# Four graph layers: normalised outputs written straight into the kept array, and the layers' loop written out

## What was changed

`normalise` writes its result into the group's place in `x_all` for the first and second layer norm; the third is written in place as before. The function `keep` and its two semaphores are gone, and those who waited for them wait for the normalised output. TensorE takes its two transposes of these outputs from `x_all`. The hardware loop over steps 6 to 15 is replaced by written-out steps, on every engine.

```diff
-        def run_layers(engine, steps):
-            for t in range(LAGS + 1):
-                steps(t, [0 <= t - lag < GROUPS for lag in range(LAGS + 1)])
-            with engine.Fori(LAGS + 1, GROUPS) as t:
-                steps(t, [True] * (LAGS + 1))
-            for t in range(GROUPS, GROUPS + LAGS - 1):
+        def run_layers(steps):
+            for t in range(GROUPS + 4):
                 steps(t, [0 <= t - lag < GROUPS for lag in range(LAGS + 1)])
...
-                transposes(0, y0).then_inc(s_x1t, 1)
+                transposes(0, cols(x_all, q)).then_inc(s_x1t, 1)
...
-                transposes(5, y1).then_inc(s_x2t, 1)
+                transposes(5, cols(x_all, q)).then_inc(s_x2t, 1)
...
-            def normalise(k, y, q, done):
+            def normalise(k, y, q, done, keep=False):
                 act.wait_ge(s_rs[k], q + 1)
                 for g in range(G):
-                    last = nc.scalar.activation(y[:, g, :], y[:, g, :], ACT.Identity, bias=lnrs[k][:, 1, g:g + 1],
+                    kept = x_all[:, bass.ds(q * G + g, 1), :].rearrange("p g n -> p (g n)")
+                    last = nc.scalar.activation(kept if keep else y[:, g, :], y[:, g, :], ACT.Identity, bias=lnrs[k][:, 1, g:g + 1],
                                                 scale=lnrs[k][:, 0, g:g + 1])
                 last.then_inc(done, 1)
-
-            def keep(y, q, ready, done):
-                act.wait_ge(ready, q + 1)
-                nc.scalar.activation(cols(x_all, q), y[:, :, :], ACT.Copy).then_inc(done, 1)
...
             def l1_relu(q):
                 act.wait_ge(s_mh, q + 1)
                 act.wait_ge(s_x2t, q)
-                act.wait_ge(s_x2k, q)
+                act.wait_ge(s_x2, q)
...
-                if on[1]: normalise(0, y0, t - 1, s_x1)
+                if on[1]: normalise(0, y0, t - 1, s_x1, True)
...
-                if on[3]: normalise(1, y1, t - 3, s_x2)
-                if on[3]: keep(y1, t - 3, s_x2, s_x2k)
-                if on[1]: keep(y0, t - 1, s_x1, s_x1k)
+                if on[3]: normalise(1, y1, t - 3, s_x2, True)
...
             def l1_residual(q):
-                pool.wait_ge(s_x1k, q + 1)
+                pool.wait_ge(s_x1, q + 1)
...
             def l2_bias(q):
-                pool.wait_ge(s_x2k, q + 1)
+                pool.wait_ge(s_x2, q + 1)
...
             def l0_sum(q):
-                dve.wait_ge(s_x1k, q)
+                dve.wait_ge(s_x1, q)
```

More of the change, by code:

```diff
@@ L151, in graph_layers_kernel @@
         s_x1 = sem("x1_ready")
-        s_x1k = sem("x1_kept")
         s_x1t = sem("x1T_in_psum")
@@ L169, in graph_layers_kernel @@
         s_x2 = sem("x2_ready")
-        s_x2k = sem("x2_kept")
         s_x2t = sem("x2T_in_psum")
@@ L416, in layers @@
                 if on[1]: l0_x1T(t - 1)
-            run_layers(pe, layers)
+            run_layers(layers)
             def edge_chunks(b, chunks, first):
@@ L556, in layers @@
                 if on[0]: l0_proj(t)
-                if on[3]: normalise(1, y1, t - 3, s_x2)
-                if on[3]: keep(y1, t - 3, s_x2, s_x2k)
-                if on[1]: keep(y0, t - 1, s_x1, s_x1k)
+                if on[3]: normalise(1, y1, t - 3, s_x2, True)
                 if on[3]: l1_x2T(t - 3)
                 if on[1]: l0_x1T(t - 1)
-            run_layers(act, layers)
+            run_layers(layers)
             def relu(n, h):
@@ L666, in layers @@
                 if on[0]: degree(t)
-            run_layers(pool, layers)
+            run_layers(layers)
             def sums(b, h, first):
@@ L883, in layers @@
                 if on[2]: l1_attention(t - 2)
-            run_layers(dve, layers)
+            run_layers(layers)
             def reduce(g, c):
```

## What the kernel has to compute

```python
x = _layernorm(x + _L0_gnn_ref(x, adj, adj, W, b))       # relu([x, (adj^T x)/degree] W^T + b)
x = _layernorm(x + _L1_gnn_ref(x, adj, W, a))            # attention: softmax(leaky(s_i + s_j)) h + adj h
x = _layernorm(x + _L2_gnn_ref(x, adj, weight, bias))    # d^-1/2 (adj + I) d^-1/2 (x weight) + bias
x = _layernorm(x + _L3_gnn_ref(x, adj, W1, b1, W2, b2, gamma, beta))
# L3, for every pair (i, j): layernorm(relu(hi[i] + hj[j] + b1) W2 + b2), then a sum over j weighted by adj
```

## The kernel as it stood

| what | value |
|---|---|
| time, median of 3 (lowest, highest) | 3124.96 us (3124.66, 3125.5) |
| the profiled execution: own time, span | 3125.98 us, 3124.2 us |
| busy over the whole span: PE, DVE, ACT, POOL | 84%, 93%, 93%, 91% |
| 150 to 200 us (layers, hardware loop): PE, DVE, ACT, POOL busy | 43.79, 43.77, 44.72, 22.76 us of 50 |
| granted TensorE clock in 150 to 200, 270 to 290, 290 to 310 us | 1.00, 0.96, 0.84 |

### Profiler output for the unedited kernel

The page is one execution under the profiler, slowest core; times in us unless marked ns, Lnnn a source line. Parts: engine busy times, 40 slices in busy tenths (PEclk is TensorE's granted clock), DMA queues, the critical chain, the costliest instruction groups (busy, mean ns, idle before and its releaser), DMA issues.

```text
span 3124.2 us, 85052 instructions
## 1 busy us (share of the span) xinstructions
PE 2611.4 (84%) x19651; PEld 2392.1 (77%) x19986; DVE 2892.8 (93%) x10504; ACT 2912.5 (93%) x10915; POOL 2834.4 (91%) x2330
## 2 busy tenths in 40 slices
PE   5887888888888888888888888888888888888887
PEld 4775777777777777777777777777778777777776
DVE  5886799999999999999999999999999999999999
ACT  4987899999999999999999999999999999999998
POOL 2444899999999999999999999999999999999997
PEclk9999899999999999999999999999999999999999
DMA  3220000000000000000000000000000000000000
GB/s 96 85 81 21 1 2 1 2 2 2 2 1 2 2 2 2 1 2 2 2 2 1 2 2 2 2 1 2 2 2 1 2 2 2 2 1 2 2 2 3
DMA packets 53341, 26.41 MB, mean 8 GB/s; under 512 B 2624, under 2 KB 53312, under 8 KB 53312
## 3 DMA queue, kind: packets, MB, share of 16 engines
q1 hardware_dynamic: 53312, 26.09, 3.0%
HBM read 21.89 MB, written 4.19 MB: 8 GB/s over the span
## 4 chain that ended last, share of the span: by engine, by line
DVE 30%; PE 27%; issue 18%; POOL 16%; ACT 5%; DVEq 2%; POOLq 1%; DMA 0%; SPq 0%; ACTq 0%
DVE acc L942 23%; PE psum L432 19%; POOL sq L691 16%; PE psum L429 5%; DVE fin L896 3%; ACT y L462 2%; DVE ss L891 2%; DVEq L939 2%; DVE rs L919 1%; ACT att L499 1%; PE psum L287 1%; POOLq L674 1%; PE psum L374 1%; POOLq L697 0%; POOL hid L674 0%
## 5 line engine op out<-in xcount | busy, mean ns | idle before, releaser
L432 PEld LDWEIGHTS psum<-w2c,hid 128*128 128x128 f32 x16384 | 2161.8, 192 | 55.6
L432 PE MATMUL psum<-w2c,hid 128*128 128x128 f32 x16384 | 2160.8, 275 | 20.5 <-issue 0.4
L942 DVE SCALAR_TENSOR_TENSOR acc<-psum,wt,acc 128x128 f32<-128x128 f32 x8064 | 2147.1, 334 | 0.0
L674 POOL TENSOR_TENSOR hid<-aT_all,bT_all 128x1024 f32 (+1 forms) x1024 | 1943.1, 1898 | 26.5 <-issue 20.6
L567 ACT ACTIVATE hid<-hid 128x1024 f32<-128x1024 f32 x1024 | 1106.7, 1081 | 0.0
L580 ACT ACTIVATE junk<-psum 128x128 f32<-128x128 f32 x4096 | 1063.8, 298 | 0.3 <-PE psum L432 0.3
L429 PE MATMUL psum<-bias,ones 128*128 128x512 bf16 x1727 | 662.4, 384 | 401.9 <-DVE acc L942 399.6
L580 ACT ACTIVATION_READ_ACCUMULATOR junk<-psum 128x1 f32 x4096 | 940.9, 231 | 0.0
L691 POOL TENSOR_TENSOR sq<-sq 128x512 f32<-128x512 f32 x512 | 655.3, 1280 | 3.1 <-ACT sq L575 3.0
L429 PEld LDWEIGHTS psum<-bias,ones 128*128 128x128 bf16 x2048 | 196.9, 96 | 534.9 <-DVE acc L942 515.4
L575 ACT ACTIVATE sq<-psum 128x1024 f32<-128x1024 f32 x512 | 518.7, 1013 | 8.9 <-PE psum L432 2.9
(11 more groups left out here) (112 smaller groups left out, 1095.4 us busy)
## 6 DMA issues: line engine op xcount, KB each, us to landing
xq<-in_x_dram SPq DMA_DIRECT2D x16, 256.0 KB, 2.9
adjq<-in_adj_dram SPq DMA_DIRECT2D x16, 256.0 KB, 2.8
x_all<-in_x_dram SPq DMA_DIRECT2D x16, 256.0 KB, 3.4
adj_all<-in_adj_dram SPq DMA_DIRECT2D x16, 256.0 KB, 3.7
adjr<-in_adj_dram SPq DMA_DIRECT2D x16, 256.0 KB, 2.8
out_dram<-x_all SPq DMA_DIRECT2D x64, 64.0 KB, 1.5
w_sb<-in_L_gnn_W_dram SPq DMA_DIRECT2D x1, 128.0 KB, 2.0
e_w_sb<-in_L_gnn_W_dram SPq DMA_DIRECT2D x1, 128.0 KB, 2.3
```

Of the source, the lines that this page charges most:

```text
L432: last = nc.tensor.matmul(z_of(c, k * BANK + m), hid[:, piece % HR, (k * BANK + m) % PIECE, :], w2c[:, :], start=False, stop=(m == BANK - ...
L674: nc.gpsimd.tensor_tensor(hid[:, h % HR, :, :], aT_all[:, bass.ds(b, 1), :].to_broadcast([P, PIECE, P]), bT_all[:, bass.ds(b, 1), h * PIEC ...
L942: nc.vector.scalar_tensor_tensor(out=a, in0=z_of(c, m), scalar=wt[:, slot, m:m + 1], in1=before, op0=ALU.mult, op1=ALU.add).then_inc(s_acc, 1)
```

## Timing with the edit

The kernel now needs 3.6% more time.

| | before | after |
|---|---|---|
| time, median | 3124.81 us (3124.05 to 3125.5, 4 runs) | 3236.44 us (3234.6 to 3240.86, 4 runs) |
| ratio, 95% interval | | 1.0359 (1.0341 to 1.0377) |
| span of the profiled execution | 3124.2 us | 3232.8 us |
| VectorE's first product of the fourth layer starts | 335.9 us | 326.4 us |
| one turn of the fourth layer's loop (one graph) | 43.53 us | 45.48 us |

The account below looks back on a forecast made before the run. The prediction took the chain of waits through ScalarE to bound the first 300 us. Ten loop steps gaining 4.0 us and steps 4, 5 and 16 gaining 0.9 us took 4.9 us off 3124.96: 3120.0 us, range 3115.5 to 3124.0.

Parts of the forecast that it names:

- The chain of waits: In the first 300 us, it returns to ScalarE in every step; a loop step takes 16.21 us.
- the pair of copies: Two ScalarE copies per step, 1.15 us together; only 0.35 us exposed, of which 0.30 us is gained per step.
- The hardware loop over the layers' steps: The loop's turn in the layers, removed by writing steps out: 0.10 us gained in each of ten loop steps.
- The sum for the layers: Ten loop steps gain 4.0 us, steps 4, 5 and 16 gain 0.9 us: together 4.9 us, 0.16%.
- The fourth layer's 2800 us: The part of the kernel after the layers, claimed to stay unchanged at 2800 us.
- The strongest way to a slower end: TensorE's clock falls one step sooner in emptying steps: some 8 us lost, 3128 us; slower by over 0.2% got 0.06.

## Looking back

### Why the prediction was wrong

The kernel became 111.6 us slower (3124.81 to 3236.44 us), and the forecast was 3120.0 us with a range of 3115.5 to 3124.0. The main cause is the place of VectorE's loop over graphs in its instruction stream. Writing out the layers' steps put 535 more instructions ahead of that loop (1192 instead of 657). From there each jump back to the loop's head leaves VectorE idle for 2.60 us, 61 times, 158.3 us in all, and a turn takes 45.48 instead of 43.53 us.

That it is the place, and not the amount of instructions or what the layers leave behind, is shown from both sides. With 40 trivial instructions put ahead of everything in the changed kernel it took 3116.31 us; with 5 it took 3235.65 us. With 28 such instructions in the old kernel, nothing else touched, it took 3240.29 us. With VectorE's layers' loop alone put back in the changed kernel it took 3116.73 us. The runs with 5 and with 28 are one run each; the kernel before stayed between 3122.02 and 3128.51 us in 19 runs beside them.

The prediction's steps, in its order:

- The chain of waits comes back to ScalarE in every step of the layers. Right: the step shrank when ScalarE's copies went, and the chain still runs through its normalise.
- Of the pair of copies, 1.15 us long, only 0.35 us is exposed, as the next copy waits for TensorE's transposes anyway. Right in kind and nearly in size: that copy (x2T) now starts 0.44 us sooner after the normalise (0.75 instead of 1.19 us), and ScalarE idles 0.75 us where the copies stood. The sum took 0.30 us of it per step; with the steps written out, taking the copies away shortened a step from 15.85 to 15.53 us, by 0.32 us.
- The hardware loop over the layers' steps costs 0.10 us per step, from a written-out step of 16.11 us against 16.21 in the loop. Wrong: a step was measured from ScalarE's second normalise to the next one, and the stretch of 16.11 us, from 93.48 to 109.59 us, begins with the last part of step 5, but nearly all of it is step 6, the loop's first. The stretch before it, 93.48 - 77.62 = 15.86 us, was the written-out step. It was in the chain of the kernel before, and it gives 0.35 us. With the steps written out and the copies kept, a step takes 15.85 us.
- The sum for the layers, 4.9 us. Too small by the trace: a step takes 15.53 instead of 16.21 us, 0.68 us less and not 0.40, and the chain through them is 7.1 us shorter. In time, the changed kernel with the 40 instructions ahead, which has no stall, is at a ratio of 0.9982 (0.9972 to 0.9991) to the kernel before, which is 5.6 us (2.8 to 8.7); the two medians are 7.4 us apart. The 4.9 us lie inside that interval, so the time alone doesn't tell the two sums apart.
- The fourth layer's 2800 us stay as they are. This is the step that failed. Its instructions did stay the same, but VectorE's were moved, and the loop lost 118.8 us by it: 61 turns of 45.48 instead of 43.53 us. The forecast put this term at nothing, as if it didn't matter where in an engine's program a loop stands.
- The strongest way to a slower end was TensorE's granted clock in the emptying steps. It was the wrong rival. The clock did fall a little sooner (0.76 against 0.84 from 290 to 310 us), but it was back sooner too (0.91 against 0.67 from 310 to 330 us), and the fourth layer's first product still started 9.5 us earlier. In the fourth layer it was 0.98 instead of 1.00 from 600 to 2600 us, but with 40 instructions put ahead it is 1.00 again, so it came with the stall, in which TensorE waits longer for VectorE's sums (451.0 us in all instead of 399.6).

The mechanism behind the place is seen in q14, the DMA queue through which VectorE's instructions are fetched. The changed kernel fetched 332 packets and 2.72 MB there, and the same kernel with 40 instructions ahead 27 packets and 0.22 MB: 305 packets more, 5 for each of 61 turns, some 41 KB per turn. From 600 to 2600 us the changed kernel has 220 such packets, 5 for each of the 44 turns that end there, and neither the kernel before nor the one with 40 instructions ahead has any. One of the five starts 1.0 to 1.3 us after the branch at the end of the turn, inside the idle time, in all 61 turns; the first product starts 2.9 to 3.2 us after the branch, and 0.42 us after it in the kernel before. So in the bad place instructions are fetched again at each turn, and VectorE idles meanwhile; in the good place none are fetched. The Trainium skill, page "Runtime: NRT & Kernel Launch", section "Instruction fetch mechanics", says that most engines hold two blocks of 256 instructions, and that a taken branch to a block that is no longer held waits for a fetch. By that rule the loop of 291 instructions fits if it touches two blocks and not if it touches three. The measured places agree: starts after 685, 1192 and 1197 instructions stall, starts after 657 and 1232 don't, and 685 and 1197 lie exactly two blocks apart. By the same section three blocks of 16 KiB would be fetched per turn, 49 KB as an estimate; the traces show 41 KB in 5 packets, and the measured number stands. Where the blocks begin wasn't measured.

### What to carry to other kernels

When a change adds or removes instructions ahead of a hot hardware loop, look at the loop too, even where its text is untouched. Compare the idle time put down to "issue" before the first operation of the body, and the packets of the instruction queues divided by the turns. If both jump, move the loop by a few dozen idle instructions, or make its body shorter (this was not tried here), before judging the change: here the same change reads as 3.6% slower or as 0.2% faster. When a written-out step is compared with one in a loop, check which step's instructions the stretch between two marks really covers.

### What the runs showed of the hardware

- A jump back in a place where packets are fetched at each turn costs VectorE 2.60 us of idle time, and otherwise nothing that can be seen: in the kernel before the first product starts 0.79 us after the last group of three began, which itself is 0.77 us long.
- VectorE's sum of two 128x128 float32 tiles in SBUF takes 0.28 us when GpSimd's sum of 1.90 us isn't under way, and 1.50 us on average beside it. The one that starts at 1510.89 us in the kernel before ends 0.14 us after GpSimd's operation, though it began in the middle of it. The Trainium skill, page "VectorE: DVE Perf Modes", section "Two Vector instructions with no wait between them", says that the second SBUF read interface, used by a Vector operation with two SBUF inputs, is shared with GpSimd; the trace agrees for the long operation. In 35 of the 64 graphs after the change the sum overlaps the last 0.09 us, on average, of another GpSimd operation (the halving of the squares), and it takes 0.28 us all the same. Of the 2.60 us of stall, 1.21 us per turn came back in this way.
- With the copies gone and of the engines TensorE alone written out, q8 has 17 packets instead of 10, and q14 its 19 as before; with VectorE's program alone made longer, by 28 instructions, q14 has 324 packets, and q8 its 10 as before. So TensorE's instructions come through q8, in packets of 16.4 KB, and VectorE's through q14, in packets of 8.2 KB.
